# Graph layer with experts: out sums ahead of in sums, two thirds of the gates in the second pass, mixed output joined to x in DRAM, expert logits on TensorE

### What is the reference?

```python
# N = 3125 nodes, C = 256 channels, E = 50000 edges; all float32
xn = layernorm(x)
# gnn
h = batchnorm(xn)
a_in  = segment_sum((h @ W_in + b_in)[src] * iw[:, None], dst)
a_out = segment_sum((h @ W_out + b_out)[dst] * ow[:, None], src)
xi = concat(a_in, a_out) @ W_x2i + b_x2i
hh = h @ W_h2h
input_gate = sigmoid(xi[:, :C] + hh[:, :C])
new_gate = tanh(xi[:, C:] + hh[:, C:])
gnn = new_gate + input_gate * (h - new_gate)
# mix: linear attention of xn with 8 heads, gated by sigmoid(gelu(layernorm(xn) @ Wg1 + bg1) @ Wg2 + bg2)
mix = (attention * gate) @ Wproj + bproj
x1 = x + gnn + mix
# experts
f = layernorm(x1)
gates = softmax(f @ gW + gb)            # 4 experts, the best 2 weighted again by softmax
return x1 + shared_mlp(f) + sum(weight * expert(f) for the best 2)
```

### What was edited?

- In the second pass, slot s brings the out entries up to (4s + 6) // 3 instead of one, with four row buffers instead of three, so that the out side is done after some 91 slots.
- In the slots that are left, TensorE makes 40 parts of the gates (h and out sums), in six of the eight banks; ScalarE copies them to chip memory. In the tail TensorE makes only the part of the in sums, VectorE adds it to the stored part, and ScalarE applies tanh to 640 columns at once.
- In the first pass x is loaded again; the output of the mixing, now made in rows, and its bias are added to it by VectorE, and the joined rows go to DRAM. The tail reads these instead of x, and GpSimd's addition of the mixed output to the gnn output goes.
- The logits of the experts are 10 small matmuls a group on TensorE instead of 20 reductions on VectorE.

```diff
+def slot_plan():
+    slots, done, made = [], 0, 0
+    for s in range(ENT):
+        upto = min(ENT, (4 * s + 6) // 3)
+        products = 0
+        if upto == ENT and done == ENT:
+            left = ENT - s
+            products = -(-(8 * NG - made) // left)
+        slots.append((range(done, upto), range(made, made + products)))
+        done, made = upto, made + products
...
@@ sync, first pass
+                if i == X_AT:
+                    sp.wait_ge(s_ctx, KC)
+                    sp.dma_start(KMAX[:, :], bproj.partition_broadcast(P)).then_inc(s_xm, 16)
+                    load_x(XMIX)
+                if i in MIXED_AT:
+                    c = MIXED_AT.index(i)
+                    sp.wait_ge(s_proj, c + 1)
+                    sp.dma_start(xm_dram[c * GN:(c + 1) * GN, :].rearrange("(b p) c -> p b c", p=P),
+                                 XMIX[:, c * GB:(c + 1) * GB, :]).then_inc(s_xms, 16)
...
@@ sync, tail
-                sp.dma_start(XL[:, 0:GB - 1, :], x[full_, :].rearrange("(b p) c -> p b c", p=P)).then_inc(s_xr, 16)
-                sp.dma_start(XL[0:n, GB - 1, :], x[rest_, :]).then_inc(s_xr, 16)
+                sp.dma_start(XL, xm_dram[g * GN:(g + 1) * GN, :].rearrange("(b p) c -> p b c", p=P)).then_inc(s_xr, 16)
...
@@ gpsimd, tail
                 for k in range(KC):
+                    gp.wait_ge(s_gates, 4 * g + 2 * k + 1)
                     gp.tensor_tensor(XH[:, k, seg], XH[:, k, seg], GNN[:, k, :], ALU.subtract).then_inc(s_dh, 1)
-                for k in range(KC):
-                    gp.wait_ge(s_mix, g * KC + k + 1)
-                    last = gp.tensor_tensor(GNN[:, k, :], GNN[:, k, :], OG[:, k, seg], ALU.add)
...
@@ scalar, second pass
+            def gate_part(n):
...
+                act.activation(YSUM[m][:, g * GN + h * HN:g * GN + (h + 1) * HN], bank[b][:, 0:HN], ACT.Copy).then_inc(free[b], 1)
...
@@ tensor, second pass
+            def gate_part(n):
+                g, q = divmod(n, 8)
+                m, h = divmod((q + 4) % 8, 2)
+                seg = slice(g * GN + h * HN, g * GN + (h + 1) * HN)
+                product(HN, [(w[:, k, m * P:(m + 1) * P], t[:, k, seg]) for w, t in ((Wh, XH), (WC[1], AOUT)) for k in range(KC)])
-            for i in range(ENT):
+            for i, (outs, parts) in enumerate(slot_plan()):
...
+                for c in outs:
+                    if c >= 2:
+                        pe.wait_ge(s_ca, c - 1)
+                    pe.wait_ge(s_ohc, c + 1)
+                    for k in range(KC):
+                        for j in range(QC):
+                            last = mm(bank[2 + c % 2][:, k * P:(k + 1) * P], CROW[c % 4][:, j, k * P:(k + 1) * P], OHC[c % 2][:, j, :],
+                                      start=j == 0, stop=j == QC - 1)
+                    last.then_inc(s_cm, 1)
...
+                for n in parts:
+                    gate_part(n)
...
@@ tensor, tail
-                    pairs = []
-                    for w, t in ((Wh, XH), (WC[1], AOUT), (WC[0], AIN)):
-                        pairs += [(w[:, k, m * P:(m + 1) * P], t[:, k, seg]) for k in range(KC)]
-                    product(HN, pairs)
+                    product(HN, [(WC[0][:, k, m * P:(m + 1) * P], AIN[:, k, seg]) for k in range(KC)])
...
+                b, ps = job()
+                for j in range(GB):
+                    for k in range(KC):
+                        last = mm(ps[:, j * NEXP:(j + 1) * NEXP], XT1[:, k, j * P:(j + 1) * P], Wgate[:, k, :],
+                                  start=k == 0, stop=k == KC - 1)
...
@@ vector, first pass
+                    rows = XMIX[:, g * GB:(g + 1) * GB, :]
+                    dve.wait_ge(s_xm, 16)
+                    dve.wait_ge(s_x[g], 32 if g < NG - 1 else 64)
+                    link(v.tensor_tensor(rows, rows, KMAX[:, :].unsqueeze(1).to_broadcast([P, GB, C]), ALU.add))
+                    for q in range(3):
...
+                        v.tensor_tensor(rows[:, 2 * q:2 * q + n, :], rows[:, 2 * q:2 * q + n, :],
+                                        ps[:, 0:n * C].rearrange("p (b c) -> p b c", b=n), ALU.add).then_inc(free[b], 1)
...
@@ vector, tail
+            def gate_sums(g, qs):
+                for q in qs:
+                    m, h = GATE_ORDER[q // 2], q % 2
+                    b, ps = next_bank()
+                    y = YSUM[m][:, g * GN + h * HN:g * GN + (h + 1) * HN]
+                    v.tensor_tensor(y, y, ps[:, 0:HN], ALU.add).then_inc(free[b], 1)
...
-                for e in range(NEXP):
-                    for j in range(GB):
-                        last = v.tensor_tensor_reduce(E2.rearrange("p k n -> p (k n)")[:, j * C:(j + 1) * C], XN1[:, j, :],
-                                                      Wgate[:, :, e], 1.0, gb_row[:, e:e + 1], ALU.mult, ALU.add,
-                                                      t_log[:, j, e:e + 1])
+                link(v.tensor_tensor(t_log, ps[:, 0:GB * NEXP].rearrange("p (j e) -> p j e", e=NEXP),
+                                     gb_row.unsqueeze(1).to_broadcast([P, GB, NEXP]), ALU.add))
```

### What does the profiler show before the change?

The page is one execution under the profiler, slowest core; times in us unless marked ns, Lnnn a source line. Parts: engine busy times, 40 slices in busy tenths (PEclk is TensorE's granted clock), DMA queues, the critical chain, the costliest instruction groups (busy, mean ns, idle before and its releaser), DMA issues.

```text
span 1498.0 us, 28535 instructions
## 1 busy us (share of the span) xinstructions
PE 1194.7 (80%) x6865; PEld 990.1 (66%) x6865; DVE 828.4 (55%) x1769; ACT 568.2 (38%) x1490; POOL 868.4 (58%) x878
## 2 busy tenths in 40 slices
PE   1065777788869897378788889999999979999978
PEld 1044565566647665277778889999999756666655
DVE  5889755566685666333444444545556164563564
ACT  6012333344352333144445445555556213213222
POOL 5157777777776776777777777777776011101110
PEclk9987898999999999798999999999999989999989
DMA  6176676687767776556666767777777000010100
GB/s 161 42 225 203 208 239 204 201 252 230 227 207 237 240 237 229 195 182 198 197 211 214 226 215 227 226 235 229 236 228 228 30 18 19 18 36 1 34 18 16
DMA packets 117018, 253.84 MB, mean 169 GB/s; under 512 B 25458, under 2 KB 43384, under 8 KB 116856
## 3 DMA queue, kind: packets, MB, share of 16 engines
q1 hardware_dynamic: 79224, 148.99, 33.2%
q0 software_dynamic: 37632, 103.01, 20.3%
HBM read 193.47 MB, written 58.46 MB: 168 GB/s over the span
## 4 chain that ended last, share of the span: by engine, by line
PE 37%; POOL 21%; issue 17%; DVE 8%; DMA 5%; ACT 5%; ACTq 2%; POOLq 2%; DVEq 1%; SPq 1%
POOL XROW L625 15%; PE bank L908 11%; PE low_banks L1077 9%; PE low_banks L908 7%; POOL rows_by_source L613 6%; DMA XROW<-xn_rows,source_rows 3%; PE low_banks L1094 2%; PE low_banks L1102 2%; POOLq L599 2%; ACT rings L814 2%; DVE low_banks L1523 2%; ACTq L377 1%; DMA rows_by_source<-rings,places_by_source 1%; PE bank L979 1%; DVE AGG_out L1253 1%
## 5 line engine op out<-in xcount | busy, mean ns | idle before, releaser
L613 POOL DMA_INDIRECT rows_by_source<-rings,places_by_source x392 | 404.5, 1032 | 178.3 <-issue 109.5
L625 POOL DMA_INDIRECT XROW<-xn_rows,source_rows x392 | 401.8, 1025 | 125.6 <-issue 106.8
L1077 PE MATMUL low_banks<-XROW,rings 128*128 x984 | 272.6, 426 | 119.0 <-DVE low_banks L1523 57.7
L1077 PEld LDWEIGHTS low_banks<-XROW,rings 128*128 128x128 f32 x984 | 200.0, 211 | 182.9 <-issue 153.4
L1094 PE MATMUL low_banks<-rings 128*128 128x128 f32 x1968 | 258.2, 287 | 78.3 <-ACT rings L814 78.1
L814 ACT ACTIVATE rings<-XROW,small 128x256 f32 x492 | 209.7, 496 | 259.3 <-POOLq L629 219.2
L1094 PEld LDWEIGHTS low_banks<-rings 128*128 128x128 f32 x1968 | 243.3, 201 | 85.7 <-issue 85.6
L789 ACT ACTIVATE rings<-low_banks x123 | 125.6, 1021 | 379.6 <-PE low_banks L1077 305.8
L1102 PE MATMUL low_banks<-rings 128*128 128x128 f32 x1968 | 247.4, 280 | 0.0
L1102 PEld LDWEIGHTS low_banks<-rings 128*128 128x128 f32 x1968 | 238.2, 198 | 0.0
L1523 DVE COPY low_banks<-small 128x1024 f32 x122 | 149.5, 1226 | 80.3 <-ACT rings L791 68.1
(11 more groups left out here) (300 smaller groups left out, 1345.8 us busy)
## 6 DMA issues: line engine op xcount, KB each, us to landing
rings<-rows_by_source SPq DMA_DIRECT2D x123, 514.0 KB
rings<-edges_by_target SPq DMA_DIRECT2D x123, 512.0 KB, 5.0
rows_by_source<-rings,places_by_source POOLq DMA_INDIRECT x392
XROW<-xn_rows,source_rows POOLq DMA_INDIRECT x392
xn_rows<-XROW SPq DMA_DIRECT2D x1, 3187.5 KB, 12.8
XROW<-in_x SPq DMA_DIRECT2D x4, 640.0 KB, 9.7
x_again<-in_x SPq DMA_DIRECT2D x5, 512.0 KB
out<-rings SPq DMA_DIRECT2D x5, 512.0 KB
```

Source lines behind the costliest of these rows:

```text
L613: gp.indirect_dma_start(row_dram[:, :], On(ap=ADDR[:, k:k + 1], axis=0), GST[q % 4][:, j, :], None).then_inc(s_sc[q % 4], 16)
L625: gp.indirect_dma_start(GATH[q % 4][:, j, :], None, xn_dram[:, :], On(ap=SRCI[:, k:k + 1], axis=0)).then_inc(s_ga[q % 4], 16)
L1077: last = mm(low[:, ds((slot + j * C).with_bounds(min_val=j * C, max_val=1024 + j * C), C)], OHT[i % 2][:, j * P:(j + 1) * P], XFLAT[:, ds( ...
```

### What were the times without the change?

| | before |
|---|---|
| time, median of 3 runs | 1506.91 us |
| profiled execution, its own time | 1499.75 us |
| its span | 1498.0 us |
| TensorE matmul busy | 1194.7 us (80%) |
| VectorE busy | 828.4 us (55%) |
| ScalarE busy | 568.2 us (38%) |
| GpSimd busy | 868.4 us (58%) |
| chain that ended last: TensorE, GpSimd, issue, VectorE | 37%, 21%, 17%, 8% |

### What did the forecast say?

TensorE was taken to bound the kernel from about 900 us, starved by GpSimd's gathers before. The terms 33 + 15 + 5 - 11 - 2 gave 40 us won, taken somewhat up: 1462 us, range 1435 to 1487 us.

### Faster or slower?

Run time went up by 2.2%.

The kernel became slower: 1536.09 us, the median of four runs (1531.92 to 1541.13), against 1505.74 us for four runs of the kernel before; the ratio is 1.0216 (95% interval 1.0167 to 1.0264). The profiled execution took 1532.46 us, its span is 1530.7 us.

A forecast was written before the change was run, and what follows sets the result against it.

The forecast's parts named there:

- the term for the first pass: First pass: VectorE's additions, about 21 us of work, of which perhaps 2 us reach the path.
- The rival: Early slots stay bound by late rows, nothing won, logits and VectorE's additions cost: about 1535 us; slower by over 1%: 0.04.
- The moved gates: Two thirds of the gates leave the tail, 87 us in all, and come back in the second pass's last 32 slots.
- the early fill: Second pass: out sums fill TensorE's idle time, about 33 us from about 630 to 900 us, then 15 us over 35 slots.
- the tail: Tail: gates fall from 26.1 to 8.7 us a group, 5 us won once at its start, logits cost 11 us.
- The wait for the first mixed rows: Start of the tail: last gate to mixed rows takes about 5 us instead of 9.8 us, 5 us won once.
- The logits: Tail: logits moved to TensorE, 20 records a group at about 0.11 us, cost 11 us in all.

### Why was the prediction wrong?

**The main cause of the measured outcome** is SyncE's queue in the first pass. SyncE issues the target columns of every entry, in order, and the change put into the same queue six waits, one on the attention's context and five on each group's mixed output, and SyncE, which runs up to three entries ahead, came to each of them before the awaited work was done. SyncE stood 114 us on them, the three buffers ran empty each time, VectorE idled 53.8 us (1.6 us before) for target columns, and the first pass ended 73.9 us later. With those six places moved four entries on and nothing else changed, the kernel took 1483.5 us instead of 1536.1 us; with the six waits alone put into the kernel before, that one took 1524.7 us instead of 1499.2 us.

**The step that failed** is the term for the first pass. The prediction listed VectorE's additions there, about 21 us of work, "of which perhaps 2 us reach the path", and nothing else. On the additions it was right, as far as that was tested. The trace of the kernel after has 16.3 us of them (VectorE's groups from 480 to 700 us: busy us, mean ns, then idle time before them):

```profile
L1543 DVE TENSOR_TENSOR AGG_in<-AGG_in,bank 128x512 f32<-128x512 f32 (+1 forms) x15 | 8.9, 597 | 3.9 <-PE bank L1090 3.4
L1539 DVE TENSOR_TENSOR AGG_in<-AGG_in,KMAX 128x1280 f32<-128x1280 f32 x5 | 7.4, 1486 | 0.0
```

With the six places moved, the kernel took 1483.5 us with these additions and 1484.7 us without them, where the runs of either scatter by 12 to 14 us. But the prediction priced the engine that does the new work and not the queue that hands it on: the line `sp.wait_ge(s_proj, c + 1)` ahead of the load of target columns was in the diff, and its price was 0 in the sum. With the 73.9 us that the first pass really lost in place of 2 us, the forecast sum of 40 us won becomes a loss of 32 us. The reload of x had no price in the sum either: with the places moved and the reload left out, the first pass ended 8.2 us earlier. Some 12 us more of the first pass's growth stay unexplained.

The row that could have told it was in the profile of before: SyncE already stood 13.9 us on the context at entry 85 (a wait of SyncE's queue: line, what it waited for, us in all, times, longest).

```profile
SPq L453 <- DVEq L1448: 13.9, 1, 13.9
```

The change put the reload's wait at entry 84, and spread the dense work over 160 jobs instead of 164, so that the same job came a little later by entries. Both moves shorten a lead that was already too short, and the reload's wait came to 31.2 us.

**The rival was right in size and wrong in kind.** It gave about 1535 us for a kernel in which the second pass stays bound by late rows, so that nothing is won, and the logits and VectorE's additions land on the path. The second pass and the tail won 41.2 us all the same, the additions did not show in the time, and of the rival's terms only the logits came, 15.8 us of TensorE's work. That its 1535 us lie beside the measured 1536.1 us is luck. A number that is hit does not bear out the mechanism that it was worked out from.

**The moved gates, the early fill and the tail were right.** The prediction had the second pass longer by 87 us of gate parts less 33 + 15 us of idle time filled, 39 us; it was 32.6 us. It had the tail shorter by 87 + 5 - 11, 81 us; it was 73.8 us. Together 42 us won were forecast and 41.2 us were measured; that the sum fits so closely is in part luck, for a miss of 6 us in the second pass and one of 7 us in the tail cancel. The early fill can be seen in the first 120 us from the first gather on, before and after: 89 and 91 of GpSimd's instructions, and TensorE's records up from 660 to 783.

```profile
627.00:747.00 120.00, 86.20 (x660) 84.14 (x661) 41.87 (x81) 47.34 (x151) 89.20 (x89) 0.86 0.63 197
...
700.90:820.90 120.00, 92.52 (x783) 90.46 (x784) 52.09 (x98) 49.48 (x162) 87.65 (x91) 0.93 0.73 237
```

Counted in sums: the in sum of slot 91 began 430.3 us after the first gather instead of 421.5 us, with 31 more out sums already done, so that 55 us of work cost 9 us; about 47 us were filled where 48 us were forecast. The miss of 6 us comes after slot 91: the last 32 slots of the kernel before took 3.80 us each for 3.57 us of sums, some 7 us that the forecast did not count as free.

How the moved gates ran is seen in the chain of the kernel after (start us, us, engine, line and records): L1155 is an in sum, L1164 out sums, L959 gates:

```profile
1113.36 1.94 PE low_banks L1155 x16
1115.30 3.57 PE low_banks L1164 x32
...
1136.74 4.31 PE low_banks L959 x16
1142.83 4.31 PE bank L959 x16
...
1191.58 2.15 PE low_banks L959 x8
1195.52 2.15 PE low_banks L959 x8
```

Two out sums in a slot take 3.57 us; when they are used up, a slot holds an in sum and two gate parts (6.09 us from one to the next), later one part (3.94 us). From 1136 to 1276 us TensorE is full, 140.00 of 140.00 us: the gates were not hidden there, they took the place of the out sums that had gone ahead.

The wait for the first mixed rows was also right: from the last gate to the transposes 4.1 us passed, about 5 us were forecast, 9.8 us it had been. The first two lines are all that is left of the gates at the head of the tail, 8.6 us for the 26.1 us before:

```profile
1276.47 4.31 PE low_banks L959 x16
1280.78 4.32 PE bank L959 x16
...
1286.70 0.03 DVE rings L1669
...
1289.18 1.09 PE low_banks L1193 x8
```

**The logits were under-sized.** 11 us were forecast for five groups; their records in the tail sum to 15.8 us, 4.8 us of the 7 us by which the tail missed its forecast:

```profile
L1202 PE MATMUL bank<-small,rings 128*128 128x4 f32 x60 | 10.2, 303 | 2.7 <-ACT rings L881 2.7
...
L1202 PE MATMUL low_banks<-small,rings 128*128 128x4 f32 x40 | 5.6, 275 | 2.0 <-ACT rings L881 2.0
```

**The range and the chances.** 0.04 for slower was far too little. The sum was made of small shifts between full engines, and no share was kept for a new wait in a queue that all engines depend on.

### What carries over to other kernels?

A wait put into an in-order queue delays everything that stands behind it in that queue. Before such a wait is added, ask what the queue feeds, how many buffers it runs ahead, and whether the awaited work will be done when the queue comes to it; the price goes with the time by which the consumer runs dry, and less with the time that the queue stands (in the kernel before with the six waits alone, the queue stood 86.6 us, VectorE ran dry for 24.4 us, and the first pass grew by 30.0 us). The place of a store or a reload is then worth more than its bytes or the work that makes its data: here four entries later turned 2.2% slower into 1.3% faster.

### What did the runs show of the hardware?

SyncE's 83.1 us before the five stores of joined rows are time in which its queue issued nothing at all, the loads of other buffers included. The Trainium skill, "DMA: Bandwidth & Descriptors", section "Anatomy of one DMA — SWDGE (gpsimd) path", says that DMA engines do not wait on semaphores and that such a wait is made by the issuing sequencer before it dispatches. The trace agrees for SyncE's own queue: the target columns at 515.42 us were issued behind the store at 513.97 us, though VectorE had read the last of the three buffers at 511.32 us (510.58 + 0.74).

The first pass's stalls show in TensorE's clock as well. From 440 to 500 us, where TensorE was busy 31.7 of 60 us, its granted clock was 0.77, against 0.95 before the change, where it was busy 55.4 us. It was 0.50 from 480 to 490 us, where TensorE did nothing, and 1.00 from 510 to 520 us: these are its two levels, 1.2 and 2.4 GHz, and a mean between them is a stretch that ran partly at the lower one. A group of eight records (L1131) took 1.99 us at 510.58 us, and 3.78 us at 523.27 us, where TensorE had had nothing to do from 517.31 us on and the clock was 0.66 (520 to 530 us).

In the tail, three groups with 200 records each took 49.7, 47.9 and 44.6 us at granted clocks of 0.90, 0.93 and 1.00. In the first of them the clock was 0.75 from 1289.2 to 1296 us, right behind the 4.1 us in which TensorE stood for the first mixed rows, and 0.58 from 1303 to 1310 us, right behind the logits; in the second it was 0.59 from 1353 to 1360 us, again behind the logits. In the third it stayed at 1.00 behind the same logits (1398.7 to 1412 us). Why it fell behind them in two groups and not in the third stays open. That the tail would take five times 44.6 us at a full clock was not tried.
